# An int8-to-bf16 cast in a feed-forward's first pass, moved from VectorE to GpSimd

## What was changed

The cast of chunks 1 to 7 goes from VectorE to GpSimd. Chunk 1 is cast before GpSimd's first product, and chunk c + 1 after the product of tile 1 of chunk c. Chunk 0, which VectorE quantises without the integers, stays as it was. A new semaphore `xq_cast` counts the casts; ScalarE waits on it before it overwrites a buffer of `xi`, TensorE before a chunk's first matmul.

```diff
@@ gpsimd
+                    def cast_x(c):
+                        pool.wait_ge(F["x_magic"], c + 1)
+                        nc.gpsimd.tensor_copy(xq[:, :, cols(c)], xi[:, c % 2]).then_inc(F["xq_cast"], 1)
+
                     pool.wait_ge(F["constants"], 3)
+                    cast_x(1)
                     for c in range(NC):
                         for t in range(1, NI, 2):
                             r = ROWS[t]
                             pool.wait_ge(F["ups_ready"], of(c, t))
                             nc.gpsimd.tensor_tensor(hid[0:r, t, cols(c)], ups[0:r, t // 2, :],
                                                     sil[0:r, t % 3, :], ALU.mult).then_inc(F["odd_ready"], 1)
+                            if 0 < c < NC - 1 and t == 1:
+                                cast_x(c + 1)
@@ scalar
                     def round_x(c):
-                        if c >= 2:
-                            act.wait_ge(F["xq_ready"], c - 1)
+                        if c >= 3:
+                            act.wait_ge(F["xq_cast"], c - 2)
@@ vector
                     def quantise(c):
                         ve.wait_ge(F["x_magic"], c + 1)
-                        if c > 0:
-                            nc.vector.tensor_copy(xq[:, :, cols(c)], xi[:, c % 2]).then_inc(F["xq_ready"], 1)
-                            return
...
-                            if t == 0 and c < NC - 1:
-                                quantise(c + 1)
@@ tensor
                     for c in range(NC):
-                        pe.wait_ge(F["xq_ready"], c + 1)
+                        if c == 0:
+                            pe.wait_ge(F["xq_ready"], 1)
+                        else:
+                            pe.wait_ge(F["xq_cast"], c)
```

More of the change, by code:

```diff
@@ L252, in build @@
         F = {n: sem("ffn_" + n) for n in """constants inverse_ready top_ready top_turned top_found top_spread scale_ready
-            x_magic x_floor xq_ready gate_done up_done silu_done ups_ready even_ready odd_ready hid_max chain
+            x_magic x_floor xq_ready xq_cast gate_done up_done silu_done ups_ready even_ready odd_ready hid_max chain
             tile_magic tile_floor tile_ready rest_magic first_clamp hq_ready down_done scaled down_turned out_ready""".split()}
```

## What the kernel has to compute

```python
def _act_fake_quant(x, clip_factor):
    scale = jax.nn.sigmoid(clip_factor) * jnp.max(jnp.abs(x)) / QMAX
    return jnp.clip(_ste_round(x / scale), -QMAX - 1.0, QMAX) * scale
...
xq = _act_fake_quant(x, clip_x[0])
gate = jnp.einsum('bsh,ih->bsi', xq, _weight_fake_quant(w_gate))   # 704 outputs
up = jnp.einsum('bsh,ih->bsi', xq, _weight_fake_quant(w_up))
h = _act_fake_quant(jax.nn.silu(gate) * up, clip_down[0])
return jnp.einsum('bsi,hi->bsh', h, _weight_fake_quant(w_down))
```

## The kernel as it stood

| | before |
|---|---|
| median of 3 runs | 671.93 us (670.13 to 674.78) |
| profiled execution's own time | 671.86 us |
| its span in the profile | 670.0 us |
| first matmul of the first pass | at 569.7 us |
| start of the reduce over all maxima (line 2345) | at 625.18 us |
| busy in the span: PE, DVE, ACT, POOL | 90%, 80%, 58%, 66% |
| mean of a GpSimd product (line 2228) | 1270 ns, 24 of them |

### One profiled run, no edit

How to read it: one execution, slowest core, us unless ns; L and a number is a source line. 1 busy time by engine, 2 the same in 40 slices (tenths; PEclk the granted TensorE clock), 3 DMA queues, 4 the chain that set the end, 5 groups by cost and what they waited for, 6 DMA issues and landing times. The chain is left out here.

```text
span 670.0 us, 14374 instructions
## 1 busy us (share of the span) xinstructions
PE 606.3 (90%) x4549; PEld 370.6 (55%) x4549; DVE 535.6 (80%) x996; ACT 389.0 (58%) x738; POOL 441.6 (66%) x540
## 2 busy tenths in 40 slices
PE   5276899999999999999999999999998996898797
PEld 3153646566767666666666576766564543333244
DVE  2867487888888797979888888879877846799886
ACT  1541456554656556555656565655545664999693
POOL 6224467786888878787869687887776683566100
PEclk9669799999999999999999999999999999999999
DMA  8408254535526272635354452717062400000024
GB/s 239 127 25 196 91 100 125 129 120 103 156 68 171 56 184 71 149 103 117 126 94 151 101 152 68 179 42 187 25 166 99 93 2 0 2 0 1 0 95 157
DMA packets 95479, 68.23 MB, mean 102 GB/s; under 512 B 5073, under 2 KB 95185, under 8 KB 95441
## 3 DMA queue, kind: packets, MB, share of 16 engines
q1 hardware_dynamic: 95440, 67.75, 38.6%
HBM read 38.11 MB, written 29.36 MB: 101 GB/s over the span
## 5 line engine op out<-in xcount | busy, mean ns | idle before, releaser
L1561 DVE TENSOR_REDUCE nm<-rg 128x2 f32<-128x512 f32 x256 | 164.9, 683 | 20.3 <-PE rg L503 18.7
L1199 ACT ACTIVATE pr<-ex 128x512 f32<-128x512 f32 x256 | 138.5, 593 | 72.0 <-PE ex L503 69.4
L1975 POOL TENSOR_TENSOR pair<-pr 128x1024 f32<-128x1024 f32 x64 | 151.0, 2359 | 7.6 <-ACT pr L1199 7.4
L503 PE MATMUL rg<-kst,qst 96*128 96x256 bf16 x512 | 92.2, 277 | 7.9 <-DVE nm L1561 5.6
L503 PE MATMUL ex<-qst,kst 98*128 98x256 bf16 x512 | 78.7, 273 | 1.2 <-ACT pr L1199 0.6
L503 PE MATMUL osum<-pr,vs 128*32 128x256 f32 x1024 | 75.3, 388 | 1.6 <-DVE tt L1589 1.6
L503 PEld LDWEIGHTS rg<-kst,qst 96*128 96x128 bf16 x512 | 37.6, 97 | 62.0 <-DVE nm L1561 41.0
L503 PE MATMUL gen<-ewt,ekv 128*128 128x256 f32 x256 | 63.3, 392 | 0.1
L503 PEld LDWEIGHTS ex<-qst,kst 98*128 98x128 bf16 x512 | 44.9, 97 | 25.3 <-issue 11.1
L1601 DVE RECIPROCAL yw<-yw 128x256 f32<-128x256 f32 x32 | 56.1, 1753 | 1.1
L2000 POOL TENSOR_TENSOR spl<-rest,spl 128x512 bf16<-128x512 f32 x32 | 37.1, 1159 | 27.4 <-ACT spl L1262 27.0
(11 more groups left out here) (166 smaller groups left out, 1237.7 us busy)
## 6 DMA issues: line engine op xcount, KB each, us to landing
split_scratch<-spl SPq DMA_DIRECT2D x32, 384.0 KB, 2.9
qst<-split_scratch SPq DMA_DIRECT2D x32, 384.0 KB, 5.6
kst<-split_scratch SPq DMA_DIRECT2D x32, 384.0 KB, 6.8
split_scratch<-spl SPq DMA_DIRECT2D x32, 256.0 KB, 2.8
xts<-in_xt SPq DMA_DIRECT2D x16, 256.0 KB, 2.8
xns<-in_xn SPq DMA_DIRECT2D x16, 256.0 KB, 3.1
split_scratch<-spl SPq DMA_DIRECT2D x32, 128.0 KB, 2.1
out_h<-x2t SPq DMA_DIRECT2D x7, 512.0 KB, 2.9
```

Source lines behind the costliest of these rows:

```text
L503: return nc.tensor.matmul(o, a, b, start=start, stop=stop)
L1199: nc.scalar.activation(pr[:, u % 4, 2 * half:2 * half + 2, :], ex[:, half, :], ACT.Exp, scale=float(FH) ** -0.5).then_inc(S["exp_done"], 1)
L1561: nc.vector.tensor_reduce(nm[:, b[1] % 2, j // 4 % 2, c:c + 2], rg[:, n % 2, :].rearrange("p (s k) -> p s k", s=2), AX.X, ALU.max, negate= ...
L1975: nc.gpsimd.tensor_tensor(ps2[:, m % 2], pr[:, 2 * m % 4], pr[:, 2 * m % 4 + 1], ALU.add).then_inc(S["pair_ready"], 1)
```

## Measured

The kernel now needs 0.55% less time.

| | before | after |
|---|---|---|
| median of 20 runs | 674.16 us (670.13 to 677.53) | 670.90 us (667.96 to 673.74) |
| ratio, 95% interval | | 0.9945 [0.9930, 0.9961] |
| profiled execution: own time, span | 671.86, 670.0 us | 669.35, 667.5 us |
| first matmul of the first pass | 569.72 us | 571.28 us |
| start of the reduce over all maxima | 625.18 us | 624.01 us |

The change made the kernel 0.55% faster; of 674 us the interval gives 2.6 to 4.7 us. In the two profiles the first pass is 2.73 us shorter. The start of the pass moved by 1.56 us the other way, though nothing ahead of it was changed, and the part behind it is 1.33 us shorter without a change there either. So single spans are not compared here: the first pass is, from its first matmul to the reduce over all maxima.

What follows compares the result with a forecast made beforehand. The prediction took VectorE to bound the first pass, with ScalarE close behind at 6.27 us a chunk. Chunks 1 to 5 at 0.3 us each plus 1.1 us in chunk 6 gave 2.6 us, hence 669.4 us, between 666.9 and 672.8.

Steps and rivals of the forecast that it cites:

- chunks 1 to 5 gain only 0.3 us each: First pass, chunks holding cast and rounding: VectorE needs about 5.2 us without the cast, ScalarE 6.27, so every 6.25 us.
- Chunk 6, with a cast and no rounding, falls to 5.45 us: First pass, chunk 6: ScalarE needs 5.1 us, VectorE 5.2; with some waiting 5.45 us, 1.1 us sooner.
- Chunk 0 and chunk 7 stay: First pass: chunk 0 waits for TensorE and ScalarE as it fills, chunk 7 had no cast; no gain in either.
- The sum of 2.6 us: Gain over the first pass: 5 x 0.3 us from chunks 1 to 5 plus 1.1 us from chunk 6, out of some 672.
- GpSimd carries the cast, at an estimated 1.2 us, without becoming the bound: First pass, GpSimd: 4.33 us a chunk of products and memset, 5.5 us with the cast, below ScalarE's 6.27.
- The rival, a cast at the two-operand price of 2.36 us: First pass: GpSimd becomes the bound at 6.7 us a chunk, kernel at about 673 us; no separate chance given.
- The total: Whole kernel: 669.4 us, between 666.9 and 672.8; faster by over 1% 0.04, within 1% 0.93, slower by over 1% 0.03.

## Looking back

### Why the prediction held, and which of its steps did not

The main cause of the measured outcome, 0.9945 [0.9930, 0.9961] of the time before: VectorE set the pace of the feed-forward's first pass, where it was busy for all of a stretch of 37.50 us, the cast took some of its time in seven of the eight chunks, and without it the pass runs at ScalarE's pace. From its first matmul to the reduce over all maxima it took 55.46 us before and 52.73 us after. With VectorE's cast put back as a load that nobody reads, beside GpSimd's, the pass took 55.45 us and the kernel 1.0006 of before.

- **VectorE's cast is worth 1.35 us a chunk, but ScalarE stands close behind, so chunks 1 to 5 gain only 0.3 us each.** This held: they came every 6.52 us before and 6.19 us after, 1.64 us in all. Two of its prices were a little off. The cast's row is 1.35 us long, but the next product starts 1.19 to 1.28 us after the cast, so VectorE needs 5.3 us without it and not 5.2. ScalarE's pace was taken as 6.27 us and rounded to 6.25, with 1.14 us for the rounding; the next activation starts 1.04 us after it, and with that the same sum gives 6.17 us. That ScalarE is the bound now is shown: without its rounding of chunks 2 to 7 the chunks came every 5.73 us and the pass took 49.20 us.
- **Chunk 6, with a cast and no rounding, falls to 5.45 us.** It fell from 6.57 to 5.76 us. This term was mis-sized, 0.8 us gained where 1.1 was forecast. VectorE had 5.3 us of work there, and it waited 0.37 us for ScalarE early in the chunk. ScalarE had come there from the rounding of chunk 5 without a gap, and that lag is about half of the miss: without the roundings of chunks 2 to 7 chunk 6 still took 5.59 us, with a wait of 0.21 us at the same place.
- **Chunk 0 and chunk 7 stay.** Here the prediction failed, in small. From the first matmul to the first product of chunk 1 the time fell from 8.93 to 8.55 us, and from the first product of chunk 7 to the final reduce it rose from 7.36 to 7.46. In chunk 0 the product of tile 4 started 6.60 us after the first matmul in every profile with a cast on VectorE, and 6.22 to 6.23 us after it in the two without that cast that keep ScalarE's rounding. ScalarE began the `sil` of this tile at the same moment before and after the change, 5.43 and 5.42 us after the first matmul, and VectorE had been idle for 2.4 us before the late product. So the cast's time itself did not delay it; why it came later is open.
- **The sum of 2.6 us** stands against 0.38 + 1.64 + 0.81 - 0.10 = 2.73 us in the pass. It came out close because one term was too large and another was missing.
- **GpSimd carries the cast, at an estimated 1.2 us, without becoming the bound.** It held: the cast took 1.04 us, the lower end of the bounds given, and with the casts of chunks 1 to 7 left out altogether the pass took 52.68 us, as long as with them. The rival, a cast at the two-operand price of 2.36 us, did not come about. (The row that gave this price was called a product; it is an addition of two f32 operands.) "GPSIMD Engine Reference" of the Trainium skill, section "Engine selection", calls operations with one input on GpSimd roughly line-rate; the trace agrees, with 1.04 us for 1024 elements in each partition, beside 2.36 us for a two-operand addition of as many.
- **The total.** Forecast were 669.4 us, from a median of 671.93 over three runs. Over 20 runs the kernel before had a median of 674.16, and the kernel after 670.90. The ratio gives 2.6 to 4.7 us, and the 2.73 us of the pass lie inside it. Nothing shows that the rest, up to 2 us, belongs to the change: the 1.33 us that the two profiles differ by behind the pass go with a lower TensorE clock in one of them. That fall came with a pass of 52.68 us too, with the casts left out, and it stayed away with a pass of 55.45 us, with VectorE's load put back.

### What to carry to other kernels

When an engine is full, look at the one next to it before pricing what leaves the full one: here some 1.2 us a chunk were taken off VectorE and 0.33 us came back, because ScalarE was already busy 36.26 of 37.50 us. A chain of waits may run through a neighbour of the engine that sets the pace. An engine with hardly any idle time is the better sign, but two engines can look so at once, as VectorE and ScalarE did before the change; taking work off one of them is the test. Compare the changed stage between two moments of its own, since the start of this pass moved by up to 3.7 us between profiles of kernels whose code ahead of it was the same.

### What the runs showed of the hardware

**A cast on VectorE waits for GpSimd.** VectorE's cast took 0.68 us in chunk 0, where GpSimd was idle, and 1.26 to 1.35 us later, always beside a product of GpSimd. The kernel before, GpSimd and VectorE in the same moment:

```profile
598.39 1.26 POOL L2228 TENSOR_TENSOR hid<-ups,sil 128x512 f32<-128x512 f32 x1 [0.39 <-ACT ups L2258]
```

```profile
598.86 1.35 DVE L2310 CAST xq<-xi 128x1024 bf16<-128x1024 int8 x1
```

The product ends at 599.65, and the cast 0.56 us behind that, at 600.21. In the next chunk the cast began 0.55 us into the product instead of 0.47; it took 1.26 us and again ended 0.55 us behind the product. With VectorE's cast put back as a load beside GpSimd's, the same was seen in both directions:

```profile
594.90 1.27 POOL L2233 TENSOR_TENSOR hid<-ups,sil 128x512 f32<-128x512 f32 x1 [0.39 <-ACT ups L2267]
595.44 1.28 DVE L2321 CAST x2t<-xi 128x1024 bf16<-128x1024 int8 x1
...
596.11 1.50 POOL L2225 CAST xq<-xi 128x1024 bf16<-128x1024 int8 x1
```

VectorE's cast ends at 596.72, 0.55 us behind GpSimd's product, and GpSimd's cast at 597.61, 0.89 us behind VectorE's; its median in that kernel was 1.50 us instead of 1.04. "SBUF — State Buffer" of the Trainium skill, section "Who interferes with whom", says that a VectorE operation in a two-port mode, which a cast can be, and a GpSimd operation hold a shared port pair by turns, and that the later one blocks until the first is done; these ends agree with it. By the difference to the 0.68 us, about half of the time that left VectorE in chunks 1 to 6 was waiting for GpSimd. Whether the cast would do as well on VectorE at a moment when GpSimd is idle wasn't tried.

**The TensorE clock can fall for eight matmuls of a stage.** At the end of chunk 1 of the second pass they took 3.32 to 3.64 us in three profiles and 2.00 us in the three others. The kernel before and the kernel after:

```profile
636.15 3.32 PE L2462 MATMUL banks<-x2t,wdt 128*128 128x512 bf16 x8 [0.83 <-DVE x2t L2356]
```

```profile
634.97 2.00 PE L2467 MATMUL banks<-x2t,wdt 128*128 128x512 bf16 x8 [0.82 <-DVE x2t L2358]
```

With the cast left out the granted clock of that stretch was 0.53, near 1.2 GHz, the lower of its two levels, and 1.00 on both sides of it. TensorE had waited 1.38 and 0.83 us for VectorE just before, in the kernels that fell and in those that did not. The three that fell are the three in which GpSimd makes no cast; whether that is chance isn't shown. The part behind the first pass took 44.8 to 45.2 us with the fall and 43.5 without it.
